# Attention scores from two heads' high and low parts in one stationary block, ScalarE's logarithm and exponential as the guess for the norms, and another order at the end of phase one

## The chip, the cores and the metric

One NeuronCore of one Trainium2 chip. The metric is the device time of one execution in microseconds (us). The kernel before takes 1956.1 us (median of 3 runs, 1955.55 to 1956.96).

## The reference

The kernel computes a gated cross-attention layer and a gated mixture of experts over 4096 tokens (2 batches of 2048) of width 512, all in float32:

```python
def layer(x, ctx):
    a = x + tanh(g_xattn) * attention(layernorm(x), ctx)       # 16 heads of 32, 128 keys per batch
    return a + tanh(g_ffn) * experts(layernorm(a))             # 16 experts, top 2, width 2048
# attention: q, k, v = linear(query), linear(ctx), linear(ctx); softmax(q k^T / sqrt(32)) v; linear
# experts: logits = x @ router_w.T + router_b; top 2, gates = softmax of the two;
#          each expert takes at most 640 rows, in the order of the tokens; gelu(x w1 + b1) w2 + b2
```

The layer norms take the mean and variance of each row and multiply by 1 / sqrt(variance + 1e-5).

## The kernel before, in words

A product in full precision is made of three matmuls in the faster type float32r: a number is split into a high part (what float32r keeps) and a low part (the rest), and high*high + high*low + low*high is summed in PSUM (`product`, L942 to L948). ScalarE writes the high parts, VectorE the low ones (the value less its high part), both reading the PSUM bank that TensorE filled.

**Phase one** (to about 495 us) goes through the tokens in 8 groups of 512 (g = 0 to 7, four tiles of 128 rows). It is a software pipeline: iteration g does the scores and the softmax of group g, the output projection of g - 1, the router of g - 2 and the norm, the turning and the query products of g + 1. An iteration has 8 half tiles (j = 0 to 7, in this document "slots"), one for each tile and each half of the 16 heads. The order of the work on every engine is written out in two tables: `SLOTS` (L75: what uses one of the two ring banks of PSUM; q = query product of a chunk of 4 heads, x2T and xT = turning a normed tile, pv = probabilities times values, O = output projection, lt, lg and rt = router) and `SIDE` (L87: VectorE's small work; "x" norms of the next group, "p" and "r" norms of the first and last two tiles after attention, "c" and "t" the choice of experts and the places of the rows in their tables). Each slot is, on TensorE: first uses, turning the probabilities of half tile j - 2 (`turn_probs`, L1006), middle uses, `scores` of half tile j (L991), last uses. On ScalarE: high parts, the exponentials of half tile j (L753, 8 instructions, each waits for VectorE's `row_max`, L1456). On VectorE: low parts, side work, reciprocals of the row sums, `row_max`. GpSimd multiplies the probabilities by the reciprocals (L645) before TensorE turns them. A ring bank is taken again only when the low part of what lay in it has been written (`take`, L950, on `work_drained`), and the scores of slot 0 wait for the second query chunk, those of slot 4 for the last.

`scores` multiplies, for each of the 2 chunks of a half tile, the block-diagonal keys of 4 heads (`kbd_h`, `kbd_l`: 128 rows, 4 times 128 columns, of which head n has rows 32n to 32n + 31 filled in its own columns) by `qT_h` and `qT_l`: three matmuls of 512 columns, six in a slot, 384 in all.

A norm's 1 / sqrt is `root_seed` (L1405, four VectorE instructions that make a guess by integer arithmetic) and three times `root_round` (L1416, a Newton step of three dependent instructions). It is used once a group for x (4 values a partition), and twice for the rows after attention (2 values each); at the start and at the end of phase one once for 4 values.

**Before the first iteration** ScalarE copies the high keys into the diagonal (L821, four instructions), writes the high part of the first query chunk (L825), two tanh (L827, L828), the second chunk (L744), and the high part of the output weights (L831).

**The end of phase one** (L1179 to L1209) is written out by hand: the last contexts, the last turned tiles of group 6, `end_output` (the projection of group 7 in two parts of six matmuls a tile), then for group 7 the residual (L1732), statistics, norm (L1757), turning, router blocks (L1159, over all 512 tokens), logits (L1166), choice and counts. VectorE's `place` (L1530, five parts) computes where the rows of a group go; part 4 writes `dest` and `entry` and raises `entry_ready`. GpSimd's queue then issues 8 small indirect DMAs for a group (`scatter`, L637) into the table of the experts' rows. `entry` is free again when all scatters of the group before are through (`entry_free`, L662 to L664; GpSimd itself waits for that, and nothing behind it on its queue starts before). Group 7 has buffers of its own (`last_dest`, `last_entry`). After the last scatter the table is read back and the first expert's rows are gathered; TensorE stands still until they come.

**Phase two** (from about 520 us) computes the 16 experts one after another, with TensorE busy nearly all the time. Each expert begins with one small Gelu on ScalarE into `spare` (L921), ahead of which a table of activation functions is loaded.

Of the kernel before, what the change touches and what calls it, by code (L numbers as in the profile page):

```python
# [98 lines left out]
SIDE_LINKS = {"stats": 1, "mean": 1, "seed": 3, "root": 3, "norm": 0, "v": 0,  # L99
# [99 lines left out]
def build(nc, x, ctxT, gx, gf, wqT, bq, wkT, bk, wvT, bv, woT, bo, rwT, rb, w1, b1, w2, b2, out):  # L199
# [4 lines left out]
    with ctx:  # L204
# [16 lines left out]
        with ExitStack() as one:  # L221
# [33 lines left out]
            qT_h = sb("qT_h", [P, DC, GT], F32R)  # L255
            qT_l = sb("qT_l", [P, DC, GT], F32R)
# [10 lines left out]
            ve = sb("ve", [P, TPG])  # L267
            nhv = sb("neg_half_var", [P, TPG])
            nt = sb("newton", [P, TPG])
# [30 lines left out]
        with ExitStack() as two:  # L300
# [19 lines left out]
            spare = sb("spare", [P, 1])  # L320
# [39 lines left out]
        xn_ready = sem("xn_ready")  # L360
        work_filled = [sem(f"work_filled{b}") for b in range(RING)]
# [81 lines left out]
        X2T_BANK = {(G - 2, 2): 4, (G - 2, 3): 5, (G - 1, 0): 4, (G - 1, 1): 5, (G - 1, 2): 6, (G - 1, 3): 7}  # L443
        X2T_COUNT = {use: i + 1 for i, use in enumerate(X2T_BANK)}
        BLOCK_BANK = {G - 2: 4, G - 1: 0}
        LOGIT_BANK = {G - 2: 5, G - 1: 1}
        COUNT_BANK = {G - 2: 5, G - 1: 2}
# [35 lines left out]
        def kbd_blocks(kbd, n):  # L483

            return kbd[n * DH:(n + 1) * DH, :].rearrange("p (b c h k) -> p b c h k", b=BATCH, c=DC, h=HQ)[:, :, :, n, :]
# [124 lines left out]
        def _(pool):  # L610
# [20 lines left out]
            def add_bo(g):  # L631
                pool.wait_ge(xr_loaded, 16 * g + 16)
                pool.tensor_tensor(xr[:], xr[:], bo_sb[:, None, :].broadcast_to([P, TPG, D]), ALU.add)\
                    .then_inc(xr_ready, 1)
# [14 lines left out]
            def step(g):  # L649
                w = Work(g)  # L650
                for j in range(NHALF):
                    if j >= 1 and w.has(0):
                        softmax_norm(g, j - 1)
                    if j == 0 and w.has(1):
# [3 lines left out]
                        add_bo(g - 1)  # L658
                    if 1 <= j < 1 + TPG and w.has(3):
                        scatter(g - 3, j - 1)  # L660
                    if j == 6 and w.has(3):
# [11 lines left out]
            for t in range(TPG):  # L673
                scatter(G - 1, t, last_dest, last_entry)
# [44 lines left out]
        def _(act):  # L719
# [9 lines left out]
            for c in range(2):  # L729
                key_hi(c)  # L730
# [1171 lines left out]
```

## Time and profile before

| | |
|---|---|
| median of 3 runs | 1956.1 us |
| the profiled execution | 1956.03 us, of which the span is 1954.3 us |
| mean granted TensorE clock | 0.978 of full speed |
| TensorE busy | 1837.4 us (94% of the span), 9682 matmuls |
| VectorE busy | 1225.2 us (63%), 3245 instructions |
| ScalarE busy | 1135.1 us (58%), 2439 instructions |
| GpSimd busy | 489.0 us (25%) |
| chain that ended last | TensorE 82%, VectorE 9%, issue 4%, ScalarE 2% |
| longest wait of TensorE | 27.2 us, for the first gathered rows of phase two (L1216) |

The profile is of one execution. PE is TensorE, DVE VectorE, ACT ScalarE, POOL GpSimd. Times of the trace are counted from the start of the span. In the timeline a line gives the start, the duration, the engine, the line of the program, the instruction, what it writes and reads, and in square brackets how long the engine stood idle ahead of it and what ended that. Neighbouring instructions overlap, so what one of them costs in a stream is the distance from its start to the next one's start, not its duration.

### The profile page before, as it was taken

The page shows a single profiled execution, that of the slowest core. Times are in us where ns is not written, and L with a number is a line of the kernel's source. Part 1 is how long each engine was busy: PE and PEld are TensorE (multiplying, and loading weights), DVE is VectorE, ACT ScalarE, POOL GpSimd, SP SyncE. Part 2 cuts the span into 40 slices and gives each one's busy share as a digit, 9 for nine tenths or more (in the row PEclk, how much of TensorE's full clock was granted, in tenths as well). Part 3 has the DMA queues.
Part 4 walks back from the last instruction along what each step waited for, and adds up shares of the span by engine and source line. Part 5 has one row for each costly group of instructions (what it writes and reads, how often), then busy time and mean ns, then how long its engine had stood idle before and what let it go on. Part 6 is the DMA issues. An engine that isn't in the chain of part 4 may idle for free.

```text
span 1954.3 us, 31185 instructions
## 1 busy us (share of the span) xinstructions
PE 1837.4 (94%) x9682; PEld 1557.1 (80%) x9683; DVE 1225.2 (63%) x3245; ACT 1135.1 (58%) x2439; POOL 489.0 (25%) x351
## 2 busy tenths in 40 slices
PE   7899999996499999999999999999999999999996
PEld 5677777774397889889988988888888888998895
DVE  8678888875366644774485468565656556448643
ACT  5777777772265544764475467665555555448543
POOL 2434445554403030321033021211303031103301
PEclk9999999997599999999999999999999999999998
DMA  6022222113335242553165244543525253426512
GB/s 232 28 81 87 86 86 75 65 61 128 99 129 146 108 124 86 145 162 113 64 188 149 81 112 162 166 137 133 148 93 160 86 151 102 123 86 187 149 61 27
DMA packets 84087, 225.06 MB, mean 115 GB/s; under 512 B 12674, under 2 KB 13314, under 8 KB 84051
## 3 DMA queue, kind: packets, MB, share of 16 engines
q1 hardware_dynamic: 63138, 181.18, 26.5%
q0 software_dynamic: 20912, 43.42, 10.7%
q8 instruction: 20, 0.33, 0.1%
q14 instruction: 17, 0.13, 0.0%
HBM read 184.04 MB, written 40.52 MB: 115 GB/s over the span
## 4 chain that ended last, share of the span: by engine, by line
PE 82%; DVE 9%; issue 4%; ACT 2%; POOL 1%; DMA 1%; DVEq 0%; SPq 0%; POOLq 0%; ACTq 0%
PE banks L945 14%; PE banks L947 14%; PE banks L946 14%; PE banks L1262 10%; PE banks L1263 10%; PE banks L1264 10%; PE banks L1216 2%; PE banks L1010 2%; PE banks L1247 1%; PE banks L1248 1%; ACT prob L753 1%; PE banks L1022 1%; DVE stats L1396 1%; DVE nmax L1459 1%; DVE y_w L1825 1%
## 5 line engine op out<-in xcount | busy, mean ns | idle before, releaser
L1799 DVE TENSOR_TENSOR h_l<-h_f,h_h 128x768 fp32r<-128x768 f32 (+2 forms) x272 | 247.1, 911 | 549.5 <-ACT h_h L901 548.8
L900 ACT ACTIVATE h_f<-banks,b_cur 128x768 f32<-128x768 f32 (+2 forms) x272 | 235.4, 866 | 459.4 <-PE banks L947 459.1
L945 PE MATMUL banks<-xT_h,w_h 128*128 128x384 f32 (+4 forms) x1344 | 445.2, 331 | 7.9 <-issue 6.5
L947 PE MATMUL banks<-xT_h,w_l 128*128 128x384 f32 (+4 forms) x1344 | 444.0, 330 | 0.0
L946 PE MATMUL banks<-xT_l,w_h 128*128 128x384 f32 (+4 forms) x1344 | 443.4, 330 | 0.0
L709 POOL DMA_INDIRECT out_rows<-y_w,tab_cur x80 | 142.0, 1775 | 976.7 <-DVE y_w L1825 962.1
L1262 PE MATMUL banks<-w_h,h_h 128*128 128x512 f32 x896 | 354.9, 396 | 7.2 <-DVE h_l L1799 6.9
L1263 PE MATMUL banks<-w_l,h_h 128*128 128x512 f32 x896 | 351.1, 392 | 0.0
L1264 PE MATMUL banks<-w_h,h_l 128*128 128x512 f32 x896 | 349.8, 390 | 0.0
L945 PEld LDWEIGHTS banks<-xT_h,w_h 128*128 128x128 f32 x1344 | 254.8, 190 | 34.5 <-DVE xT_l L1790 7.9
L946 PEld LDWEIGHTS banks<-xT_l,w_h 128*128 128x128 f32 x1344 | 254.7, 190 | 16.8
L947 PEld LDWEIGHTS banks<-xT_h,w_l 128*128 128x128 f32 x1344 | 254.9, 190 | 10.5
L890 ACT ACTIVATE w_h<-raw_w 128x512 fp32r<-128x512 f32 x258 | 162.9, 631 | 130.5 <-PE banks L1264 96.7
L901 ACT ACTIVATE h_h<-banks,b_cur 128x768 fp32r<-128x768 f32 (+2 forms) x272 | 233.2, 858 | 0.0
L753 ACT ACTIVATE prob<-banks,nmax 128x128 f32<-128x128 f32 x512 | 179.8, 379 | 46.0 <-DVE nmax L1459 45.5
L1262 PEld LDWEIGHTS banks<-w_h,h_h 128*128 128x128 f32 x896 | 168.6, 188 | 39.0 <-DVE h_l L1799 8.4
L1264 PEld LDWEIGHTS banks<-w_h,h_l 128*128 128x128 f32 x896 | 168.4, 188 | 36.6
L1263 PEld LDWEIGHTS banks<-w_l,h_h 128*128 128x128 f32 x896 | 168.9, 188 | 27.7
L1784 DVE TENSOR_TENSOR w_l<-raw_w,w_h 128x512 fp32r<-128x512 f32 x258 | 176.6, 685 | 8.9 <-ACT w_h L890 8.3
L645 POOL TENSOR_TENSOR prob<-prob,rinv 128x1024 f32<-128x1024 f32 x64 | 121.3, 1896 | 240.2 <-DVE rinv L1467 240.2
L1778 DVE TENSOR_TENSOR w_l<-raw_w,w_h 128x512 fp32r<-128x512 f32 x258 | 176.2, 683 | 0.2 <-ACT w_h L878 0.2
L878 ACT ACTIVATE w_h<-raw_w 128x512 fp32r<-128x512 f32 x258 | 162.7, 631 | 8.4 <-DVEq L1772 8.4
(207 smaller groups left out, 2614.2 us busy)
## 6 DMA issues: line engine op xcount, KB each, us to landing
raw_w<-in_w SPq DMA_DIRECT2D x258, 512.0 KB, 4.1
out_rows<-x SPq DMA_DIRECT2D x33, 256.0 KB, 3.0
xr<-in_x SPq DMA_DIRECT2D x8, 1024.0 KB, 8.1
x_sb<-in_x SPq DMA_DIRECT2D x7, 1024.0 KB, 6.1
xn_rows<-xn SPq DMA_DIRECT2D x28, 256.0 KB, 2.2
b_sb<-in_b SPq DMA_DIRECT2D x16, 256.0 KB, 10.5
xg<-xn_rows,tab_next POOLq DMA_INDIRECT x85, 3.9
xn_rows<-x SPq DMA_DIRECT2D x5, 256.0 KB, 3.3
```

What stands on the lines that cost most here:

```text
L753: ins = act.activation(prob[:, j % 2, h, :], psum[:, 2 * (j % 2) + bank, (h % HQ) * KEYS:(h % HQ + 1) * KEYS], ACT.Exp, bias=nmax[:, j % 2 ...
L900: act.activation(h_f[:, u % 2, cols], h_filling(u)[:, cols], ACT.Gelu, bias=bias)
L901: return act.activation(h_h[:, u % 2, cols], h_filling(u)[:, cols], ACT.Gelu, bias=bias)
L945: pe.matmul(dst, ah, bh, start=(i == 0), stop=False)
L946: pe.matmul(dst, ah, bl, start=False, stop=False)
L947: ins = pe.matmul(dst, al, bh, start=False, stop=(i == n - 1))
L1262: pe.matmul(y, hh, wh, start=first, stop=False, skip_group_check=not first)
L1263: pe.matmul(y, hh, wl, start=False, stop=False, skip_group_check=not first)
L1264: ins = pe.matmul(y, hl, wh, start=False, stop=True, skip_group_check=not first)
L1778: dve.tensor_tensor(w1_l[:, n], raw1[:, r, n * D:(n + 1) * D].rearrange("p (c n) -> p c n", c=DC), f32(w1_h[:, n]), ALU.subtract).then_inc ...
L1784: dve.tensor_tensor(w2_l[:, n], raw2[:, r, n * D:(n + 1) * D], f32(w2_h[:, n]), ALU.subtract).then_inc(w2_split, 1)
L1799: return dve.tensor_tensor(h_l[:, u % 2, cols], h_f[:, u % 2, cols], f32(h_h[:, u % 2, cols]), ALU.subtract)
```

## The change

Three things change together.

**Scores.** `qT_h` and `qT_l` become one tile `qT` with two blocks a chunk. Block a holds, in its own 64 rows (two heads), the high parts, and in the other 64 rows the low parts of the same two heads. `kbd_h` is filled a second time, two heads further on (`(n + 2) % HQ`), so that one matmul of 256 columns gives high*high + low*high for two heads; a second one with `kbd_l`, filled as before, adds high*low. A slot has 8 matmuls of 256 columns for 6 of 512. The high part of a query chunk takes ScalarE two instructions of 64 partitions for one of 128, the low part takes VectorE two for one.

**Norms.** VectorE writes minus half the variance (one instruction, `root_half`), ScalarE takes a logarithm and an exponential of it (`root_seed`, at the end of slots 1, 4 and 6, behind the exponentials), and VectorE makes one Newton step (`root_round`) for three. Both functions have to lie in one table, so the tables are now loaded by hand: one at the start, two around the tanh, one for Gelu at the end of phase one. The small Gelu at the head of each expert goes.

**End of phase one.** The last parts of group 5's `place` come after VectorE's norms; the output projection is issued chunk by chunk, with the chunks that are ready ahead of the last turned probabilities; group 6's `place` comes as a whole behind the last norm, and its scatter takes `last_dest`/`last_entry`, group 7's takes `dest`/`entry`, for which only group 5's scatters have to be through; the router of group 7 goes tile by tile; GpSimd adds the output bias in two halves.

```diff
 SIDE = [
     (["x stats 0"], ["x stats 1"], ["x stats 2", "x stats 3"]),
-    (["x mean"], ["x seed", "x root 0"], ["x root 1", "x root 2", "x norm 0"]),
-    ([], ["x norm 1"], []),
+    (["x mean"], ["x half"], []),
+    (["x root", "x norm 0"], ["x norm 1"], []),
     (["p stats 0"], ["c 0"], ["x norm 2", "c 1", "v"]),
-    (["p stats 1", "c 2"], ["x norm 3", "p mean"], ["p seed", "t 0"]),
-    (["r stats 2", "p root 0"], ["p root 1", "p root 2"], ["p norm 0", "p norm 1"]),
-    (["r stats 3"], ["r mean", "r seed"], ["t 1"]),
-    (["r root 0", "t 2"], ["r root 1", "r root 2", "t 3", "r norm 2", "r norm 3"], ["t 4"]),
+    (["p stats 1", "c 2"], ["x norm 3", "p mean"], ["p half", "t 0"]),
+    (["r stats 2"], ["p root"], ["p norm 0", "p norm 1"]),
+    (["r stats 3"], ["r mean", "r half"], ["t 1"]),
+    (["r root", "t 2"], ["t 3", "r norm 2", "r norm 3"], ["t 4"]),
 ]
...
-                    if j == 6 and w.has(3):
+                    if j == 6 and w.has(3) and not (isinstance(g, int) and g == G + 1):
                         pool.wait_ge(scattered, (g - 2) * (16 * 2 * TPG))
                         pool.sem_inc(entry_free, 1)
...
-                scatter(G - 1, t, last_dest, last_entry)
+                scatter(G - 1, t)
...
-            act.activation(tgx[:], ones[:, 0:1], ACT.Tanh)
+            act.preload_act_table_set("natural_log_exp_and_others")
+
+            def root_seed(what, count, to, a, b):
+                act.wait_ge(var_halved[what], count)
+                act.activation(log_var[:, a:b], nhv[:, a:b], ACT.Ln, scale=-2.0).then_inc(log_taken[what], 1)
+                act.wait_ge(log_taken[what], count)
+                act.activation(to[1][:, a:b], log_var[:, a:b], ACT.Exp, scale=-0.5).then_inc(root_seeded[what], 1)
...
+            def query_high(c, src):
+                for a in range(2):
+                    own = halves(a)
+                    ins = act.activation(qT[own, c, a, :], src[own, :], ACT.Identity, bias=bq_sb[own, c:c + 1])
+                ins.then_inc(q_hi, 1)
...
             for n in range(HQ):
-                ins = act.activation(kbd_blocks(kbd_h, n), k_rows(k_high, n), ACT.Copy)
-            ins.then_inc(kbd_h_ready, 1)
+                act.activation(kbd_blocks(kbd_h, n, n), k_rows(k_high, n), ACT.Copy)
             act.wait_ge(bq_scaled, 1)
             act.wait_ge(first_query_filled, 1)
-            act.activation(qT_h[:, 0, :], psum[:, QUERY_BANK, :], ACT.Identity, bias=bq_sb[:, 0:1]).then_inc(q_hi, 1)
+            query_high(0, psum[:, QUERY_BANK, :])
+            for n in range(HQ):
+                ins = act.activation(kbd_blocks(kbd_h, n, (n + 2) % HQ), k_rows(k_high, n), ACT.Copy)
+            ins.then_inc(kbd_h_ready, 1)
             act.wait_ge(gates_loaded, 16 * 2)
+            act.preload_act_table_set("exp_and_others")
             act.activation(tgx[:], gates_in[:, 0:1], ACT.Tanh).then_inc(tanh_done, 1)
             act.activation(tgf[:], gates_in[:, 1:2], ACT.Tanh).then_inc(tanh_done, 1)
+            act.preload_act_table_set("natural_log_exp_and_others")
             query_hi(w, 1)
...
-                act.activation(spare[:], b1_cur[:, 0:1], ACT.Gelu)
...
-                    off = (g // GPB) * (DC * HQ * KEYS) + c * HQ * KEYS
-                    kh, kl = (k[:, bass.ds(off, HQ * KEYS)] for k in (kbd_h, kbd_l))
-                    ins = product(psum[:, 2 * (j % 2) + n, :], [(qT_h[:, c, ts], qT_l[:, c, ts], kh, kl)])
+                    for a in range(2):
+                        off = (g // GPB) * (DC * HQ * KEYS) + (c * HQ + 2 * a) * KEYS
+                        dst = psum[:, 2 * (j % 2) + n, 2 * a * KEYS:2 * (a + 1) * KEYS]
+                        pe.matmul(dst, qT[:, c, a, ts], kbd_h[:, bass.ds(off, 2 * KEYS)], start=True, stop=False)
+                        ins = pe.matmul(dst, qT[:, c, a, ts], kbd_l[:, bass.ds(off, 2 * KEYS)], start=False, stop=True)
...
             turn_probs(G - 1, NHALF - 2)
             end_rows(G - 2, 2)
+            for t in range(2):
+                end_output(t, 0)
+            pe.wait_ge(exp_done, NHALF * G)
+            for t in range(2, TPG):
+                end_output(t, 0)
             pe.wait_ge(end_context_drained, 1)
             end_rows(G - 2, 3)
-            end_output(0, 0)
-            end_output(1, 0)
-            end_blocks(G - 2)
-            pe.wait_ge(exp_done, NHALF * G)
-            end_output(2, 0)
-            end_logits(G - 2)
-            end_output(3, 0)
+            for t in range(2):
+                end_output(t, 1)
             turn_probs(G - 1, NHALF - 1)
+            end_blocks()
             end_context(2)
             end_context(3)
+            end_logits()
+            for t in range(2, TPG):
+                end_output(t, 1)
+            pe.wait_ge(end_context_drained, DC - 1)
+            for t in range(TPG):
+                end_output(t, 2)
+                end_output(t, 3)
...
+            def query_low(c, src):
+                for a in range(2):
+                    own = halves(a)
+                    ins = dve.scalar_tensor_tensor(out=qT[halves(1 - a), c, a, :], in0=src[own, :],
+                                                   scalar=bq_sb[own, c:c + 1], in1=f32(qT[own, c, a, :]),
+                                                   op0=ALU.add, op1=ALU.subtract)
+                return ins
...
-            for part in range(2, 5):
-                place(None, G - 2, part)
+            end_counts(G - 2)
+            for part in range(5):
+                place(None, G - 2, part, last_dest, last_entry)
             end_logits(G - 1)
             end_counts(G - 1)
             for part in range(5):
-                place(None, G - 1, part, last_dest, last_entry)
+                place(None, G - 1, part)
```

## Rows read from the trace of the kernel before

**Rows 1.** Windows: span, then busy PE, PEld, DVE, ACT, POOL, clock, DMA share, GB/s.

```profile
301.00:355.60 54.60, 51.98 (x299) 39.43 (x298) 45.47 (x147) 40.52 (x158) 27.97 (x18) 1.00 0.23 77
464.00:480.00 16.00, 9.51 (x44) 7.80 (x48) 14.02 (x60) 2.39 (x4) 0.65 (x1) 0.81 0.41 148
```

**Rows 2.** Waits of the trace from 301 to 355 us: us, times, longest.

```profile
PE banks L1045 <- DVE oT_l L1453: 1.5, 1, 1.5
...
PE banks L1022 <- DVE qT_l L1447: 0.3, 1, 0.3
```

**Rows 3.** Timeline of TensorE, scores of slot 7 and a context behind slot 1.

```profile
335.53 0.48 PE L945 MATMUL banks<-kbd_h,qT_h 128*128 x1
...
337.00 0.40 PE L945 MATMUL banks<-xnT_h,wq_h 128*128 128x512 f32 x1
...
352.35 1.07 PE L1022 MATMUL banks<-probT,v_cur 128*32 128x512 f32 x8
```

**Rows 4.** Timeline of TensorE in an expert: twelve matmuls of 256 columns, first and next.

```profile
902.41 0.28 PE L945 MATMUL banks<-xT_h,w_h 128*128 128x256 f32 x1
...
903.84 0.40 PE L1262 MATMUL banks<-w_h,h_h 128*128 128x512 f32 x1
```

**Rows 5.** Timeline of ScalarE in slot 7.

```profile
334.80 0.74 ACT L744 ACTIVATE qT_h<-banks,bq_sb 128x512 fp32r<-128x512 f32 x1
335.37 1.09 ACT L763 ACTIVATE probT<-banks 128x1024 f32<-128x1024 f32 x1
```

**Rows 6.** Timeline of VectorE in slots 7 and 1.

```profile
335.57 0.75 DVE L1447 SCALAR_TENSOR_TENSOR qT_l<-banks,bq_sb,qT_h 128x512 fp32r<-128x512 f32 x1 [1.66 <-ACT qT_h L744]
336.24 0.15 DVE L1420 TENSOR_TENSOR newton<-x_rstd 128x2 f32<-128x2 f32 x1
...
351.03 0.75 DVE L1447 SCALAR_TENSOR_TENSOR qT_l<-banks,bq_sb,qT_h 128x512 fp32r<-128x512 f32 x1 [1.24 <-ACT qT_h L744]
```

**Rows 7.** Timeline of ScalarE at the start.

```profile
0.88 1.28 ACT L721 ACT_TABLE_LOAD   x1 [0.88 <-PEq L1892]
...
19.83 3.20 ACT L821 ACTIVATE kbd_h<-oT_h 32x1024 fp32r<-32x1024 f32 x3
...
26.93 0.69 ACT L744 ACTIVATE qT_h<-banks,bq_sb 128x512 fp32r<-128x512 f32 x1 [1.79 <-PE banks L947]
27.52 1.91 ACT L831 ACTIVATE wo_h<-probT 128x2048 fp32r<-128x2048 f32 x1
```

**Rows 8.** Timeline of TensorE at the end of phase one.

```profile
442.86 1.09 PE L1010 MATMUL banks<-ident,prob 128*128 128x128 f32 x8
...
448.03 1.12 PE L1156 MATMUL banks<-ident,xn 128*128 128x128 f32 x4 [1.71 <-DVE oT_l L1715]
...
449.80 0.63 PE L1148 MATMUL banks<-wo_h,oT_l 128*128 128x512 f32 x1
...
469.50 0.39 PE L1148 MATMUL banks<-wo_h,oT_l 128*128 128x512 f32 x1
```

**Rows 9.** Timeline of VectorE at the end of phase one.

```profile
472.43 0.17 DVE L1409 TENSOR_SCALAR ve<-x_mean_var 128x4 f32<-128x4 f32 x1
...
474.88 1.91 DVE L1428 TENSOR_SCALAR x_sb<-xr,x_mean_var,x_rstd 128x512 f32<-128x512 f32 x4
...
484.51 0.22 DVE L1721 TENSOR_TENSOR logits<-banks,rb_sb 128x64 f32<-128x64 f32 x1 [4.88 <-PE banks L1169]
...
488.32 0.29 DVE L1729 COPY counts<-banks 128x128 f32<-128x128 f32 x1 [1.21 <-PE banks L1177]
...
493.28 0.16 DVE L1580 TENSOR_SCALAR trash_f<-trash_f 128x8 f32<-128x8 f32 x1
```

**Rows 10.** Timeline of GpSimd at the end of phase one.

```profile
480.44 0.97 POOL L639 DMA_INDIRECT slot_table<-entry,dest  x1 [15.79 <-DVE trash_f L1580]
...
489.34 0.96 POOL L639 DMA_INDIRECT slot_table<-entry,dest  x1 [0.30 <-issue]
496.78 0.97 POOL L639 DMA_INDIRECT slot_table<-last_entry,last_dest  x1 [6.48 <-DMA slot_table<-entry,dest]
```

More of the change, by code:

```diff
@@ L360, in build @@
         xn_ready = sem("xn_ready")
+        var_halved = {what: sem(f"var_halved_{what}") for what in ("x", "p", "r", "end")}
+        log_taken = {what: sem(f"log_taken_{what}") for what in ("x", "p", "r", "end")}
+        root_seeded = {what: sem(f"root_seeded_{what}") for what in ("x", "p", "r", "end")}
         work_filled = [sem(f"work_filled{b}") for b in range(RING)]
@@ L810, in step @@
                         exps(g, j, 1)
+                    if j in SEED_STEP and w.has(SIDE_LAG[SEED_STEP[j]]):
+                        what = SEED_STEP[j]
+                        to, a, b = {"x": (x_mv, 0, TPG), "p": (pair_mv, 0, 2), "r": (pair_mv, 2, 4)}[what]
+                        root_seed(what, g - SIDE_LAG[what] + 1, to, a, b)
             w = Work(-1)
@@ L866, in _ @@
             end_gate(G - 2)
-            for t in range(TPG):
+            root_seed("end", 1, pair_mv, 0, TPG)
+            for t in range(3):
                 end_rows(G - 1, t)
-            end_blocks(G - 1)
+            last_blocks(0)
+            end_rows(G - 1, 3)
+            for t in range(1, TPG):
+                last_blocks(t)
             end_gate(G - 1)
+            act.preload_act_table_set("gelu_and_others")
             act.drain().then_inc(phase1_done, 1)
@@ L1601, in piece @@
                         row_means(to, a, b)
-                    elif rest[0] == "seed":
-                        root_seed(to, a, b)
+                    elif rest[0] == "half":
+                        root_half(what, to, a, b)
                     elif rest[0] == "root":
-                        root_round(to, a, b)
+                        root_round(what, g - lag + 1, to, a, b)
                     else:
@@ L1621, in drain, with step @@
                     take_counts(w)
-            def step(g, links):
+            def step(g, links, hold=False):
                 steps.enter(links)
@@ L1643, in step @@
                     for name in after_max:
-                        piece(w, g, name)
+                        if not hold or name not in HELD:
+                            piece(w, g, name)
                     for u in after:
@@ L1665, in _ @@
             row_means(x_mv, 0, TPG)
-            root_seed(x_mv, 0, TPG)
-            for _ in range(3):
-                root_round(x_mv, 0, TPG)
+            root_half("x", x_mv, 0, TPG)
+            root_round("x", 1, x_mv, 0, TPG)
             for t in range(TPG):
@@ L1692, in _ @@
             dve.wait_ge(q_hi, 1)
-            dve.scalar_tensor_tensor(out=qT_l[:, 0, :], in0=psum[:, QUERY_BANK, :], scalar=bq_sb[:, 0:1],
-                                     in1=f32(qT_h[:, 0, :]), op0=ALU.add, op1=ALU.subtract)
+            query_low(0, psum[:, QUERY_BANK, :])
             query_weights_lo(2, 3)
@@ L1707, in _ @@
             base += links_of(LOOP[0]) * (LOOP[1] - LOOP[0])
-            for g in range(LOOP[1], G):
+            for g in range(LOOP[1], G - 1):
                 step(g, base)
                 base += links_of(g)
-            steps.enter(base)
+            step(G - 1, base, hold=True)
             def end_context(c):
```

170 lines of the change are left out of this document (98 added, 72 removed).

## The prediction

> **What bounds the kernel now.** I read the page first, then the windows of phase one, the waits inside one iteration, and the timeline of each engine at the start, in one iteration and at the end. Phase two is bound by TensorE; the change takes from it only a small Gelu and its table load, on ScalarE ahead of each expert, where ScalarE then still waits for TensorE. I count nothing there. So three stretches of phase one decide.
>
> One iteration takes some 54.2 us (the window of [rows 1] is a little longer), and TensorE is busy in 51.98 of 54.60. But VectorE is busy in 45.47 and ScalarE in 40.52, and where TensorE does wait, it waits for low parts from VectorE: 1.5 us ahead of the router blocks, 0.3 ahead of a context, because a query chunk's low part isn't out [rows 2]. TensorE has the most work, and the two others are close behind it. At the end of phase one it is otherwise: TensorE is busy in 9.51 of 16 us, at a clock of 0.81 [rows 1], and a chain of single steps runs from the last output matmul to GpSimd's last scatter.
>
> **Scores, on TensorE.** Six matmuls of 512 columns take 335.53 to 337.00, 1.47 us [rows 3]. Twelve of 256 columns, each with a block of its own to load, take 902.41 to 903.84, so 0.119 each [rows 4]. Eight are 0.95, and I add 0.08 for the fill that the first one of a slot shows: 1.03. That is 0.44 a slot, 3.5 an iteration. If a matmul of 256 columns took here what one of 512 does, a slot would be 0.5 longer instead; [rows 4] are the same instruction and I take their value.
>
> **Query parts, on ScalarE and VectorE.** A high part takes ScalarE 0.57 to the next start (334.80 to 335.37 [rows 5]), a low part VectorE 0.67 (335.57 to 336.24 [rows 6]). Do two halves of 64 partitions cost twice that, or once? The key copy works on 32 partitions and takes 3.20 for three, 1.07 each [rows 7], the copy of 128 partitions with as many elements a partition takes 1.09 [rows 5]: the partitions make no difference. So a chunk's drain is 0.57 + 0.67 = 1.24 longer (bounds 0 and 1.24; I take 1.24).
>
> TensorE takes the bank of a query product again soon, and meets this three times an iteration. In slot 7 the low part is out at 336.32 and TensorE wants the bank at 337.00 [rows 3, 6]: 0.7 in hand. Now TensorE comes 0.44 earlier, the drain is 1.24 longer, and the logarithm and exponential stand ahead of the high part on ScalarE (0.3, an estimate from two dependent instructions with 0.1 to 0.2 each): a new wait of 1.3. In slot 0 there is a wait already [rows 2]; the drain's 1.24 and the 0.44 add to it, and about 0.8 goes because VectorE's second and third Newton steps no longer stand ahead: +0.9. Behind slot 1 the low part is out at 351.78 and the context starts at 352.35 [rows 3, 6]: 0.57 in hand, so a wait of 1.1 to 1.2.
>
> **Norms.** Each of the three uses in an iteration loses 9 VectorE instructions of some 0.2, 5.4 us in all, and the four low halves give 2.7 back. Newton steps are placed behind waits that ScalarE has met by then. But they weren't on TensorE's path except ahead of the router blocks, and that low part now waits for its high part, behind the exponentials of slot 1, which themselves are later by the two halves of the last query chunk: the 1.5 us stay. In slots 3 to 5 VectorE loses almost nothing, it is already later than TensorE there, and two slots' gain (0.9) goes into waits for it.
>
> The iteration: waits +1.3 + 0.9 + 1.2 + 0.9 = 4.3 against 3.5 saved, 0.7 to 0.8 longer. Seven times that is 5.1, less 0.8 for the last group, which has no queries behind it: **+4.3 us**. Bounds: if the drain cost nothing more, the 3.5 stay less 0.9, so 18 us faster in seven; if each wait is 0.3 larger than I worked out, 6 slower still.
>
> **Start.** Before the second query chunk's high part ScalarE gets: a second half of the first chunk (0.6), four more key copies (4.3), two table loads of 1.28 [rows 7]. That is 7.5, of which 1.8 is idle today (the wait ahead of 26.93): +5.7. The first scores need that chunk's low part. The high part of the output weights, 1.9, is hidden today under a query product (27.52 to 29.43 [rows 7]) and now stands in front of the third chunk, whose low part is ahead of the first row maxima on VectorE: with the second halves +7.1. The fourth chunk's halves stand between the first exponentials and the first reciprocals: +8.4. The first group runs on this softmax chain, TensorE waits for it, so nothing takes it back but one shorter score step: **+8.0 us** (bounds 5.7 and 9.5). The table load's row shows 1.28 and the next instruction right behind it. The Trainium skill, ScalarE: Activation LUTs, section What ACT_TABLE_LOAD costs, adds a drain of about 1.38 us to every switch; by that the start would be 2.8 later and the sum +0.5.
>
> **End of phase one.** After the turning at 442.86 [rows 8] TensorE's remaining work up to the last output matmul is 48 output matmuls of 0.23 (11.0), two turnings of probabilities and two of rows (2.6), contexts 1.9, blocks and logits 1.8: about 17.3, and in the new order little of it has to wait, because 18 output matmuls and more are ready whenever a low part isn't. So it ends at 460.3 instead of 469.9 [rows 8]. Today's order waits four times for 0.9 to 1.7 and runs 11 matmuls at the lower clock level (0.63 for 0.39 [rows 8]). Then statistics, unchanged. Guess and Newton steps take 472.43 to 474.88, 2.45 [rows 9]; now one instruction, two on ScalarE with their hops, and three: 1.4. The last norm ends at 466.15 instead of 476.8, 10.6 earlier. Behind it: counts and all of `place` 5.1 (488.32 to 493.44 [rows 9]), 0.8 to the first scatter, eight scatters of 0.96 + 0.30 [rows 10], 10.2: GpSimd is free at 482.2. Group 7's entries come at 480.8: its logits can be taken at 472, as VectorE is done with group 6, and from there it is 8.9 (484.51 to 493.44 [rows 9]). They are in time, so GpSimd starts the last scatters at 482.2 instead of 496.78 [rows 10]: **-14.6 us** (bounds -11 and -17). Of that some 2.5 is that it no longer waits for group 6's scatters to land (6.48 of idle). If the cover (TensorE's ready output matmuls) is gone, the old waits come back, 3 us.
>
> **Sum.** +8.0 + 4.3 - 14.6 = -2.3 against the profiled 1956.03 (the median is 0.1 above): 1953.8 us. Some 0.2%, or 3.9 us, is what a measurement of this kernel tells from no change; this lies within it.
>
> **Rivals.**
>
> *VectorE's relief counts.* With 2.7 us less work an iteration VectorE is no longer behind in slots 2 to 6, the 1.5 us wait ahead of the router blocks and the 0.9 go, and the iteration gets 1 to 1.5 shorter than today. For it: VectorE's busy share [rows 1] is the highest of the two helpers. Against: the order, in which most of the relief lies where it is waiting anyway. Seven times -1.2 is -8.4; with start and end -15, 1941 us. Chance 0.25.
>
> *The clock falls in the repeated part.* TensorE then has four waits of 1.2 to 1.7 in slots 7 to 2. At the end of phase one it stands idle for 1.71 ahead of 448.03 [rows 8], and as long once more shortly before; of the output matmuls that follow 11 run at the level of 1.2 GHz (0.63 us instead of 0.39 [rows 8]), about 2.2 us lost. From three such falls on, the kernel is slower than before by more than 0.2%; at one an iteration it is +15, 1968 us. Against: today's waits of 1.5 don't do it (clock 1.00 [rows 1]). Chance 0.22, with the case that the waits are just longer than worked out, which ends there too.
>
> *The short matmuls are not short.* If loading the block sets the pace, a slot gains nothing and the waits stay: some 20 us slower than the forecast, 1974. Against: [rows 4]. Chance 0.05.
>
> **How the numbers follow.** Forecast as worked out 0.48, with a range of its own from 1947 to 1959: 0.33 of it within 0.2%, 0.15 faster. Faster in all 0.15 + 0.25 = 0.40, same 0.33, slower 0.22 + 0.05 = 0.27. The range 1940 to 1966 holds the forecast, most of the first rival and half of the second.
>
> **What would show it.** Scores as groups of 256 columns starting 0.12 apart; TensorE waiting for `qT` at the second query product of slot 7 and at both contexts after it, 1 us or more each; an iteration near 55 us; the first exponential near 40 us instead of 33; the last scatters from about 494 us by the new trace's own count (482 plus the 12 gained by start and iterations). It is wrong if the iteration is shorter than 53.5 or longer than 56, if the first exponential is before 37, or if the last scatters wait for entries, not for GpSimd's queue.

## The result, and the profile of the kernel after

The changed kernel takes 1982.4 us (median; 1980.8 to 1984.8) where the kernel before took 1956.0 on the same chips: ratio 1.0133, 95% interval 1.0120 to 1.0145. It is 26.4 us slower and lies outside the predicted range. The profiled execution has a span of 1983.0 us against 1954.3, so there are 28.7 us to find in the trace; I had forecast -2.3. (The profiled execution is the slowest of four, which is why 28.7 is more than 26.4.)

VectorE's first reduction to row maxima in each slot gives a ruler for phase one, and GpSimd's scatters and gathers give one for its end. All numbers are starts, in us, of one profiled execution each; "group" is from one group's slot 0 to the next one's.

| | before | after | difference |
|---|---|---|---|
| first row maxima | 31.8 | 40.7 | +8.9 |
| group 0 | 46.7 | 52.4 | +5.7 |
| group 1 | 50.8 | 54.3 | +3.4 |
| group 3 (granted clock 0.97 after, 1.00 before) | 54.2 | 58.5 | +4.3 |
| group 4, 5 | 54.15 | 56.95 | +2.8 each |
| last row maxima | 441.1 | 475.7 | +34.6 |
| from there to the last scatter | 64.6 | 52.1 | -12.5 |
| last scatter to first gather | 6.1 | 7.8 | +1.6 |
| first gather to the fourth expert | 305.5 | 310.3 | +4.8 |

Start and group 0 together cost 14.6, the other groups 20.0. The end gives back 10.9 by the first gather, and the first experts lose nearly 5. Behind the fourth expert the distance stays within 1 us of 28.7.

TensorE's waits in two iterations (us in total, times, longest), after:

```profile
PE banks L1070 <- DVE qT_high_over_low L1517: 6.5, 4, 1.6
PE banks L1093 <- DVE oT_l L1528: 3.5, 2, 1.8
PE banks L991 <- DVE qT_high_over_low L1517: 2.9, 2, 1.4
PE banks L991 <- DVE xnT_l L1511: 1.5, 2, 0.8
PE banks L1108 <- DVE chosen L1603: 1.4, 2, 0.7
PE banks L1058 <- POOL prob L654: 1.1, 2, 0.6
```

An iteration now waits three times for a query chunk, 1.4, 1.6 and 1.6 us. Before it waited once, for 0.3 [rows 2]. Next the scores and one drain, on TensorE, ScalarE and VectorE, in slot 7:

```profile
363.34 0.36 PE L1050 MATMUL banks<-kbd_h,qT_high_over_low 128*128 x1
363.54 0.28 PE L1051 MATMUL banks<-kbd_l,qT_high_over_low 128*128 x1
...
364.25 0.28 PE L1051 MATMUL banks<-kbd_l,qT_high_over_low 128*128 x1
365.96 0.50 PE L991 MATMUL banks<-xnT_h,wq_h 128*128 128x512 f32 x1 [1.44 <-DVE qT_high_over_low L1517]
```

```profile
363.00 1.36 ACT L769 ACTIVATE qT_high_over_low<-banks,bq_sb 64x512 fp32r<-64x512 f32 x2
364.38 1.02 ACT L792 ACTIVATE probT<-banks 128x1024 f32<-128x1024 f32 x1
```

```profile
364.39 1.51 DVE L1517 SCALAR_TENSOR_TENSOR qT_high_over_low<-banks,bq_sb,qT_high_over_low 64x512 fp32r<-64x512 f32 x2 [3.04 <-ACT qT_high_over_low L769]
365.94 0.16 DVE L1489 TENSOR_TENSOR newton<-x_rstd 128x2 f32<-128x2 f32 x1
```

The eight short matmuls run from 363.34 to about 364.37, the 1.03 us that I had worked out. But a pair of halves takes ScalarE 1.38 to its next start and VectorE 1.55, where a whole chunk took 0.57 and 0.67 [rows 5, 6]. The drain is 1.69 longer, beyond the upper bound of 1.24: **the two halves don't overlap at all**, while a whole chunk overlaps with the instruction behind it.

### The profile page after: what moved, and what is told of

It reads as the page before. It is cut to its first block, busy times and chain, and to the rows that moved or that the text cites. A ratio compares the mean times of both kernels' runs of the same rounds, so it can differ in the third digit from the quotient of the medians.

```text
span 1983.0 us, 31277 instructions
## 1 busy us (share of the span) xinstructions
PE 1817.8 (92%) x9834; PEld 1557.7 (79%) x9835; DVE 1227.4 (62%) x3068; ACT 1151.4 (58%) x2494; POOL 489.7 (25%) x352
## 4 chain that ended last, share of the span: by engine, by line
PE 75%; DVE 9%; ACT 9%; issue 5%; POOL 1%; DMA 1%; DVEq 0%; ACTq 0%; SPq 0%; POOLq 0%
PE banks L991 12%; PE banks L993 12%; PE banks L992 12%; PE banks L1336 10%; PE banks L1337 10%; PE banks L1338 10%; ACT prob L782 5%; DVE nmax L1534 2%; PE banks L1290 2%; DVE qT_high_over_low L1517 1%; PE banks L1321 1%; PE banks L1322 1%; ACT qT_high_over_low L769 1%; PE banks L1058 1%; DVE stats L1470 1%
## 5 line engine op out<-in xcount | busy, mean ns | idle before, releaser
L991 PE MATMUL banks<-xT_h,w_h 128*128 128x384 f32 (+4 forms) x1344 | 445.6, 332 | 12.5 <-issue 10.8
```

The costliest lines, as they stand in the source:

```text
L991: pe.matmul(dst, ah, bh, start=(i == 0), stop=False)
```

## The experiments

The table gives what all of them left in phase one, in the same measures. "Steady" is one of groups 2 to 5 at the full granted clock; "end" is from the last row maxima to the last scatter. Ratios are to the kernel before on the same chip.

| kernel | ratio [interval] | first maxima | group 0 | steady | end |
|---|---|---|---|---|---|
| before | 1 | 31.8 | 46.7 | 54.15 | 64.6 |
| after | 1.0133 [1.0120, 1.0145] | 40.7 | 52.4 | 56.95 | 52.1 |
| e1 | 0.9976 [0.9965, 0.9986] | 31.3 | 46.7 | 54.2 | 56.5 |
| e2 | 0.9964 [0.9952, 0.9977] | 32.75 | 46.8 | 53.6 | 51.75 |
| e3 | 1.0104 [1.0086, 1.0122] | 39.7 | 49.8 | 55.85 | 52.4 |
| e4 | 1.0171 [1.0154, 1.0188] | 33.5 | 52.6 | 58.5 | 65.0 |
| e5 | 1.0014 [1.0004, 1.0024] | 31.6 | 49.0 | 54.55 | 63.0 |
| e6 | 1.0111 [1.0094, 1.0128] | 36.7 | 51.5 | 56.9 | 51.7 |
| e7 | 1.0161 [1.0142, 1.0179] | 37.0 | 53.6 | 57.85 | 56.9 |
| e8 | not comparable, see there | 37.3 | 46.6 | 51.95 | 52.5 |
| e9 | 1.0098 [1.0083, 1.0114] | 37.5 | 49.8 | 55.85 | 52.3 |
| e10 | 0.9964 [0.9952, 0.9976] | 34.3 | 46.7 | 53.55 | 52.7 |
| e11 | 1.0037 [1.0026, 1.0049] | 31.95 | 49.6 | 54.9 | 64.8 |
| e12 | 1.0099 [1.0078, 1.0120] | 32.6 | 49.05 | 57.2 | 66.3 |

### The parts one by one: e1, e2, e7

**e1** is the kernel before with the new end of phase one alone. Against the changed kernel it takes back the scores (as in e2) and the norms (as in e7).

> The kernel before with the reordered end of phase one alone: the old scores, the old query drains and the three Newton steps on VectorE stay. Theory (the end was worth what it showed, the loss is elsewhere): the last norm guess keeps its 2.4 us instead of 1.4, so about 12 us faster than before, 1942 to 1946 us, ratio 0.994; the first row maxima at 31.8 us and an iteration of 54.15 us as before; last scatters start near 485. Rival (the end gains only because the scores and norms are new as well, or it costs phase two its 5 us): ratio above 0.997, and the distance from the last scatter to the second expert's rows is 5 us longer than before.

**e2** is the changed kernel without its scores, and so with four key copies at the start instead of eight:

```
-                    for a in range(2):
-                        pe.matmul(dst, qT[:, c, a, ts], kbd_h[...], start=True, stop=False)
-                        ins = pe.matmul(dst, qT[:, c, a, ts], kbd_l[...], start=False, stop=True)
+                    ins = product(psum[:, 2 * (j % 2) + n, :], [(qT_h[:, c, ts], qT_l[:, c, ts], kh, kl)])
...
-                for a in range(2):
-                    ins = act.activation(qT[own, c, a, :], src[own, :], ...)
+                act.activation(qT_h[:, c, :], src, ACT.Identity, bias=bq_sb[:, c:c + 1]).then_inc(q_hi, 1)
```

> The changed kernel without its scores: the old block of four heads, query chunks drained by one instruction each, four key copies instead of eight; ScalarE's guess for the norms and the new end stay. Theory (the scores with their drains are what loses; the guess costs only its table loads at the start): first row maxima near 35.5 us, an iteration of 54.0 to 54.3, the end 13 us shorter, so 1944 to 1948 us, ratio 0.995. Rival (the guess on ScalarE is what delays the high parts, TensorE waits for the query chunk of slot 7): an iteration of 55 us or more and 1955 us or more. For phase two: if the 5 us lost in its first experts belong to the guess (table loads, other code on ScalarE), they are lost here too.

**e7** is the changed kernel without ScalarE's guess:

```
-                    elif rest[0] == "half":
-                        root_half(what, to, a, b)
+                    elif rest[0] == "seed":
+                        root_seed(to, a, b)
```

> The changed kernel without ScalarE's guess: the new scores, halves, key copies and the new end stay, the seeds and three Newton steps are back on VectorE, the table loads are gone. Theory (the halves make the drain longer; the guess is nearly neutral in the repeated part because what it takes from VectorE about pays for what it puts on ScalarE): an iteration of 57 to 58.5, as VectorE gets its 5.4 us back on top of the halves; the start 2.8 us earlier than in the changed kernel; 1985 to 1992 us, ratio 1.015 to 1.018. Rival (the logarithm and exponential ahead of the high parts are what TensorE waits for): the iteration falls to 55.5 or less and the kernel is at 1970 us or below.

e1 is faster by 0.24%, 4.6 us in the medians, not the 12 that I expected. Its last scatter is 8.1 us earlier, counted from the last row maxima, but 1.9 go on the way to the first gather and 3 more in the first expert. That is what the rival had said: above 0.997, with 5 us lost between the last scatter and the second expert. e2 comes to 0.9964, 1950.1 us, where I expected 1944 to 1948; the loss in the first experts is there too. Its first row maxima are earlier than expected (32.75 for 35.5), and its iteration is 53.6, shorter than before and than the 54.0 to 54.3 that I expected: the guess is worth 0.6 us an iteration and another 4.8 at the end, and costs 1.5 at the start. With the scores in place the guess is worth 0.9 an iteration (57.85 without, 56.95 with). So it doesn't delay the high parts enough to matter, and my theory for e7 held: 1.0161 inside 1.015 to 1.018. Only that kernel's start came 3.7 us earlier instead of 2.8. The scores with their drains are the loss: they take 0.9964 to 1.0133.

### What two halves cost: e4, e5

Both start from the kernel before and touch only the repeated query drains:

```
+                for a in range(2):
+                    own = slice(a * (P // 2), (a + 1) * (P // 2))
+                    ins = act.activation(qT_h[own, c, :], wbank(w.bank("q", c))[own, :], ...)
...
+                    ins = dve.scalar_tensor_tensor(out=qT_l[own, c, :], in0=wbank(w.bank("q", c))[own, :], ...)
```

and in **e5** the same with 256 of the 512 columns, on all 128 partitions.

> The kernel before with one thing else: each query chunk's high and low part in the repeated steps is taken by two instructions of 64 partitions instead of one of 128, into the same places; scores, norms, start and end as before. It computes the same. Theory (two instructions on different partitions do not run side by side; each costs more than half of nothing: 64 partitions take as long as 128, and the second begins when the first ends): the pair takes 1.36 to 1.38 on ScalarE and 1.51 on VectorE instead of 0.57 and 0.67 from one start to the next, the drain is 1.7 longer, the two waits of TensorE for a query chunk get about 1.2 and 0.8 us longer, an iteration 1.0 to 3 us longer: ratio 1.004 to 1.011. Rival (the drain is not what TensorE waits for in the changed kernel): under 0.3 us an iteration, ratio under 1.001.

> The kernel before with the same two drains in two halves of 256 columns instead of 64 partitions, to tell what the second instruction costs by itself. Theory (the time is a fixed part for each instruction and a part for its columns, the partitions are free): the pair takes about 0.25 more than the single one (ScalarE 0.8, VectorE 0.9), the drain is some 0.5 longer, and an iteration is 0 to 0.7 us longer: ratio 1.000 to 1.003, well below that of the halves of partitions. Rival (each extra instruction costs the same whatever its shape): the ratio is that of the halves of partitions.

The low parts on VectorE, first e4, then e5, each with the next start:

```profile
302.45 1.51 DVE L1452 SCALAR_TENSOR_TENSOR qT_l<-banks,bq_sb,qT_h 64x512 fp32r<-64x512 f32 x2 [2.29 <-ACT qT_h L746]
304.00 0.16 DVE L1423 TENSOR_TENSOR newton<-x_rstd 128x2 f32<-128x2 f32 x1
```

```profile
300.24 0.88 DVE L1452 SCALAR_TENSOR_TENSOR qT_l<-banks,bq_sb,qT_h 128x256 fp32r<-128x256 f32 x2 [1.40 <-ACT qT_h L746]
301.03 0.37 DVE L1405 BATCH_NORM_AGGREGATE x_mean_var<-stats 128x2 f32<-128x6 f32 x4
```

On VectorE two halves of partitions take 1.55, two halves of columns 0.79, a whole chunk 0.67 [rows 6]. An additional instruction costs 0.12; one on another half of the partitions costs 0.88. The iteration follows: 54.55 with halved columns (1.0014, as expected), 58.5 with halved partitions, which is 1.0171 and worse than I expected (1.011 at most). The Trainium skill, VectorE: DVE Perf Modes, section Two Vector instructions with no wait between them, has a rule for this: an instruction that starts in another quadrant of 32 partitions than the last read or write of that memory is held until every earlier Vector instruction has finished. These rows agree (a half at partition 64 behind one at 0 is held, and so is what follows at 0; the columns' halves start in one quadrant and overlap).

e4 also shows that longer drains are enough for the loss of the first groups: group 0 takes 52.6 and group 1 54.25, as in the changed kernel (52.4 and 54.3). In group 0 the loss has two parts. From the row maxima of slots 0, 6 and 7 to the next ones it is 1.7, 0.9 and 1.7 longer, in e4 and in the changed kernel: TensorE has little work there, and row maxima, exponentials and drains follow each other. The other part is a lower granted clock. From the row maxima of slot 2 to those of slot 3, kernel before, changed kernel and e5 (columns as in [rows 1]):

```profile
43.14:47.78 4.64, 2.53 (x16) 2.21 (x17) 2.94 (x5) 3.44 (x17) 2.12 (x2) 1.00 0.00 0
53.89:59.72 5.83, 3.72 (x18) 3.73 (x19) 2.94 (x6) 3.93 (x17) 3.30 (x2) 0.61 0.00 0
43.20:49.88 6.68, 4.57 (x16) 3.89 (x17) 2.94 (x6) 3.93 (x17) 3.79 (x2) 0.57 0.00 0
```

TensorE is busy 1.2 and 2.0 us longer with nearly the same work, and the stretch is longer by as much. So e5, whose drains grew by 0.3 only, loses 2.3 in group 0, and 2.0 of them here.

### Chain or queue: e3, e11, e12

I took the high part and the low part as one chain at whose end TensorE waits. **e3** shortens that chain in the changed kernel without taking work away; **e11** and **e12** lengthen it in the kernel before on one engine alone.

```
-                ins.then_inc(q_hi, 1)
+                    act.activation(qT[own, c, a, :], ...).then_inc(q_hi, 1)
...
                 for a in range(2):
                     own = halves(a)
+                    dve.wait_ge(q_hi, 2 * n + a - 1)
```

> The changed kernel with one thing else: ScalarE signals each half of a query chunk's high part, and VectorE's low half begins behind the first of them instead of behind both. The instructions and their order are the same. Theory (the two halves run one after the other on both engines, the drain is 1.7 us longer, and TensorE waits for its end at three places of an iteration): the chain gets 0.6 to 0.7 us shorter, an iteration 1.5 to 2.0 us shorter (55.0 to 55.5 instead of 56.9), the start 1.5 us, together 12 to 15 us faster than the changed kernel, near 1969 us, ratio to before 1.006 to 1.008. Rival (the engines' whole load sets the pace, not the length of the chain): nothing is saved, as the busy times are the same; 1980 to 1984 us.

e11 is e4's first half of the diff (ScalarE), e12 its second (VectorE).

> The kernel before with only ScalarE's high part of each query chunk in two instructions of 64 partitions; VectorE's low part stays one instruction. With both split an iteration took 58.5 us instead of 54.2 (+4.3). Theory (TensorE waits for the end of the chain high part, low part, with 0.6 to 0.7 us in hand at two of three places): +0.8 on the chain costs about 0.1 to 0.2 at each of those two, 0.8 where it already waits, and 0 to 0.5 elsewhere: an iteration +1.0 to 1.8 us, ratio 1.003 to 1.007. Rival (each split costs its share of the engine's load, in proportion): high and low each half of the 4.3, and equal.

> The kernel before with only VectorE's low part of each query chunk in two instructions of 64 partitions; ScalarE's high part stays one instruction. Theory (as for the high part alone: the chain counts, not which engine it is on): an iteration +1.0 to 1.8 us, and the two single splits together well below the 4.3 us of both, because the time in hand is used up once by each: their sum 2.0 to 3.6. Rival (VectorE, the busier of the two helpers, carries the loss): the low split alone costs 3 us or more an iteration, the high split alone under 1.

My theory fell here, and the rival of e12 held. The high halves alone add 0.75 an iteration, the low halves alone 3.0. The rival had said under 1 and 3 or more. Together that is 3.75 of the 4.3 that both cost. TensorE's waits in one iteration, e11, then e12:

```profile
PE banks L1048 <- DVE oT_l L1456: 1.5, 1, 1.5
PE banks L1025 <- ACT probT L766: 0.4, 1, 0.4
PE banks L1041 <- DVE qT_l L1450: 0.3, 1, 0.3
PE banks L1025 <- DVE qT_l L1450: 0.3, 1, 0.3
```

```profile
PE banks L1022 <- DVE qT_l L1449: 1.7, 2, 1.2
PE banks L1045 <- DVE oT_l L1456: 1.5, 1, 1.5
PE banks L1038 <- DVE qT_l L1449: 1.1, 1, 1.1
```

VectorE's timeline in slots 7 and 0 of e12 shows why:

```profile
298.61 1.00 DVE L1428 TENSOR_SCALAR xn<-x,x_mean_var,x_rstd 128x512 f32<-128x512 f32 x2
299.52 1.51 DVE L1449 SCALAR_TENSOR_TENSOR qT_l<-banks,bq_sb,qT_h 64x512 fp32r<-64x512 f32 x2
301.06 0.17 DVE L1570 TENSOR_SCALAR den<-den 128x4 f32<-128x4 f32 x1
...
302.31 0.16 DVE L1583 TENSOR_SCALAR trash_f<-trash_f 128x8 f32<-128x8 f32 x1
302.75 1.51 DVE L1449 SCALAR_TENSOR_TENSOR qT_l<-banks,bq_sb,qT_h 64x512 fp32r<-64x512 f32 x2 [0.28 <-issue]
304.30 0.69 DVE L1396 BATCH_NORM_STATS2 stats<-x_sb 128x6 f32<-128x512 f32 x1
```

Two of the four low parts don't begin when their high part is out, but when VectorE reaches them in its own queue: no idle time ahead of 299.52, and 0.28 of issue ahead of 302.75. There a later high part costs nothing, and what is added on VectorE's queue counts almost in full: four low parts that are 0.88 longer make the iteration 3.0 longer, four high parts that are 0.81 longer make it 0.75 longer. In e11 the two low parts of this pair start 1.4 and 1.0 after their high halves are done (294.43 behind 293.00, 296.77 behind 295.78), so ScalarE's additional 0.81 disappears. Only the other two wait for ScalarE. That fits with e3, which gained a part only: signalling halves can help just those two. Its iteration was 55.85 at the full clock instead of 56.95, which is 1.1 and not 1.5 to 2.0. And in groups 1, 2, 4 and 5 the granted clock fell. A window with such a fall and one without:

```profile
149.00:206.00 57.00, 50.00 (x308) 39.53 (x308) 43.93 (x122) 43.69 (x165) 19.44 (x10) 0.97 0.21 75
206.00:263.00 57.00, 48.70 (x312) 38.56 (x316) 45.47 (x128) 45.00 (x166) 28.60 (x18) 1.00 0.22 74
```

(columns as in [rows 1]; e3). Groups 2, 4 and 5 took 57.3 to 57.4, 1.5 more than group 3 without a fall. The changed kernel had one such group, the 58.5 of the first table. In the medians e3 gained 4.7 us, by the two ratios some 5.7, not 12 to 15; that the falls took a part of the rest fits the groups' times, but only one execution of each was profiled.

### What the short scores are worth: e8

```
-                for a in range(2):
-                    own = halves(a)
-                    ins = act.activation(qT[own, c, a, :], src[own, :], ...)
-                ins.then_inc(q_hi, 1)
+                act.activation(qT[:, c, 0, :], src, ACT.Identity, bias=bq_sb[:, c:c + 1]).then_inc(q_hi, 1)
```

and the low part likewise into `qT[:, c, 1, :]`. The matmuls stay, but multiply the wrong pairs.

> The changed kernel, but a query chunk is taken by one high part and one low part of 128 partitions each, as before the change: all high parts lie in the first block and all low parts in the second, so the scores multiply the wrong pairs, while every matmul, its shape and its order stay. It measures what the short score slots are worth when the drains do not get longer. Theory (the halves' chain is the whole loss of the iterations, and the scores themselves are worth 0.44 a slot): an iteration of 50.5 to 51.8 instead of 56.9, no waits of TensorE for the query parts above 0.5 us; the start 3 to 4 us earlier than in the changed kernel; 1932 to 1945 us, ratio 0.988 to 0.994. Rival (behind the drains the softmax chain of VectorE, ScalarE and GpSimd is the next bound and takes the shorter slots back): an iteration of 53 us or more, and 1950 us or more.

```profile
PE banks L1090 <- DVE oT_l L1521: 4.6, 3, 1.8
PE banks L1105 <- DVE chosen L1596: 2.8, 4, 0.7
PE banks L988 <- DVE xnT_l L1508: 2.4, 3, 0.8
PE banks L1055 <- POOL prob L654: 1.5, 2, 0.8
```

These are TensorE's waits from 250 to 420 us. None is for a query part any more, and the iteration is 51.95, just above the range that I gave. So whole drains are worth 5.0 us an iteration, and the last row maxima come at 432.7 instead of 475.7. The scores are worth 1.6 an iteration (53.6 in e2), not the 3.5 that TensorE saves: low parts of the normalised rows, the counts and the router's context are late next. The whole time (1955.8 us) says nothing, since these scores send tokens to other experts: behind the tenth expert this execution is 17.6 us ahead of the kernel before, which would make some 1939 us, and of the next three experts one takes 7.5 us less and one 21.7 more than there.

### The start, and repairs: e6, e9, e10

```
-            for n in range(HQ):
-                ins = act.activation(kbd_blocks(kbd_h, n, (n + 2) % HQ), k_rows(k_high, n), ACT.Copy)
+                ins = pool.tensor_copy(kbd_blocks(kbd_h, n, (n + 2) % HQ), k_rows(k_high, n))
...
+            query_hi(w, 1)
             act.wait_ge(gates_loaded, 16 * 2)
```

> The changed kernel with a cheaper start: the four additional key copies are made by GpSimd, which is idle from 8 to 48 us there, and the second query chunk's high part is taken ahead of the gates' Tanh and its two table loads. Nothing is changed in the iterations. Theory (ScalarE's row of work ahead of the second query chunk sets the first row maxima): the second chunk's high part ends 7 us earlier, the first row maxima begin 4 to 6 us earlier than at 40.7, and that comes through to the end, as each later group is a constant distance behind: 4 to 6 us faster than the changed kernel, 1976 to 1979 us. Rival (the output weights' high part and the table loads, now ahead of the third chunk, take it back: the third chunk is what the first row maxima wait for): under 1.5 us is gained.

ScalarE's start, after:

```profile
26.49 4.26 ACT L859 ACTIVATE kbd_h<-oT_h 32x1024 fp32r<-32x1024 f32 x4
30.77 1.28 ACT L862 ACT_TABLE_LOAD   x1
...
32.38 1.28 ACT L865 ACT_TABLE_LOAD   x1
33.68 1.38 ACT L769 ACTIVATE qT_high_over_low<-banks,bq_sb 64x512 fp32r<-64x512 f32 x2
35.08 1.91 ACT L868 ACTIVATE wo_h<-probT 128x2048 fp32r<-128x2048 f32 x1
```

e6 has its first row maxima at 36.7, 4.0 earlier, and is 5.3 us faster in the medians (4.3 by the ratios), as expected. **e9** is e6 with e3's signals.

> The changed kernel with both repairs: the low halves start behind their own high half, and the start is relieved (four key copies on GpSimd, the second query chunk ahead of the Tanh). Theory (the two act at different places and add up; what the shorter waits give back in the iterations is partly taken by a lower granted clock, as an iteration takes 55.85 us at the full clock and 57.3 with a fall): first row maxima near 35.5 to 36.5, iterations of 55.8 to 57.4, 1971 to 1974 us, ratio 1.007 to 1.009. Rival (the clock falls in the former come from where the iterations happened to stand and are gone here): all iterations 55.8, 1965 to 1968 us.

The two add up in part at most: 1.0098 beside 1.0111 and 1.0104 (1976.65, 1977.1 and 1977.7 us), with intervals that overlap, and not the 1.007 to 1.009 that I expected. In the profiled execution the starts of groups 0 and 1 do keep both gains in part (87.3 for the second group's slot 0, against 88.2 and 89.45), groups 1, 2, 4 and 5 have the clock falls again (the last three take 57.35 to 57.4), and from the first gather on 4.7 us are lost in the experts, where e3 lost 2.2 and e6 1.1. Why is open. **e10** is e2 with the second query chunk ahead of the table loads.

> The changed kernel without its scores, and the second query chunk's high part ahead of the gates' Tanh with its two table loads. Theory (the table loads stood in front of that chunk for 1.5 us of the first row maxima, and everything behind is a constant distance later): row maxima start near 31.3 instead of 32.75, and the kernel is 1 to 1.5 us faster than without this, 1948.5 to 1949.5 us, ratio 0.9955 to 0.9965. Rival (the loads are as much in the way of the third chunk): no difference, 1950 us.

That brought nothing: the first row maxima came at 34.3, later than e2's 32.75, as the loads now stand in front of the third chunk. The rival was right. **e2 and e10 are the fastest versions with the whole computation: 1950.1 and 1950.9 us, both 0.36% under the kernel before.**

## Why the prediction was wrong

- **The step that failed is the cost of the query parts.** I took two half instructions at 0.57 and 0.67 each, the pitch of whole ones that overlap. They cost 0.69 and 0.78 each, so the drain got 1.69 longer instead of 1.24, and my bound of 1.24 was no bound. The row for it stood in [rows 7]: three key copies of 32 partitions in 3.20, 1.07 each, no overlap. I read from it only that partitions don't matter. With it the iteration came to 56.95, beyond the 56 that I had named as a sign of being wrong.
- **And that cost was followed as a chain instead of through VectorE's queue.** I had the three waits at the right places, as 1.3, 1.2 and 1.1 to 1.2; they are 1.4, 1.6 and 1.6. That is 0.9 or so of the 2.1 us between +0.7 and +2.8. Another 0.8 is in the waits next to them: the normalised rows' low part (0.8 for 0.2), the counts (0.7, new), the router blocks (1.8 for 1.5) and GpSimd's probabilities (0.6 for 0.5), 1.7 more where I had put 0.9 for slots 3 to 5. The last 0.4 stand in no wait of the trace.
- **The first groups.** I counted the start once, +8.0 (bounds 5.7 and 9.5), of which 7.1 ahead of the first row maxima. They came 8.9 later, but group 0 then lost another 5.7, 4.3 of them where the drains are on the path and 1.2 at the lower clock, and group 1 lost 3.4. e4 has both losses with nothing else changed than the drains.
- **Scores.** The slot is 1.03, as worked out. The repeated part as a whole was forecast at +4.3 and is +20.0 behind slot 0 of group 1.
- **Norms.** "Not on TensorE's path" was not quite right: 0.6 us an iteration of VectorE's relief does arrive (e1 to e2), the first rival's mechanism at half its size, with the wait ahead of the router blocks still there (1.8 in e2).
- **Table loads.** Each takes 1.28 and the next instruction starts at 1.30. The Trainium skill, ScalarE: Activation LUTs, section What ACT_TABLE_LOAD costs, adds a drain of some 1.38 to a switch; no such gap stands in these rows.
- **End of phase one**, forecast -14.6. From the turning to the last output matmul it is 18.07 (477.83 to 495.90) where it was 26.64 [rows 8], 8.6 less for a forecast 9.6; the guess takes 1.27 (498.84 to 500.11) for a forecast 1.4. GpSimd does its scatters without a pause, as worked out:

```profile
516.79 0.98 POOL L648 DMA_INDIRECT slot_table<-last_entry,last_dest  x1 [0.30 <-issue]
518.08 0.97 POOL L648 DMA_INDIRECT slot_table<-entry,dest  x1 [0.30 <-issue]
...
532.28 0.91 POOL L700 DMA_DIRECT2D tab_next<-slot_table  x1 [3.46 <-DMA slot_table<-entry,dest]
```

  From the last row maxima to the last group's first scatter it is 42.4 instead of 55.7, so 13.3 of the 14.6 came. At the last scatter 12.5 are left, as two in the row take longer, and the first gather follows the last issue by 1.6 more than before; I had counted the issues alone.
- **Phase two** was costed at nothing and lost 4.8. In the first expert TensorE now stands 3.35 us with nothing in the profile that it waits for, ahead of its first matmul of the code for this expert's number of tokens; before it waited 0.84 there, for VectorE. First after, then before:

```profile
549.03 0.68 PE L991 MATMUL banks<-xT_h,w_h 128*128 128x384 f32 x1 [3.35 <-issue]
```

```profile
522.65 0.68 PE L945 MATMUL banks<-xT_h,w_h 128*128 128x384 f32 x1 [0.84 <-DVE xT_l L1790]
```

  All kernels here with the new end have this wait of 2.9 to 4.1, except e7; no kernel with the old end has it. What it hangs on is open. Such waits of about 3 us stand at the second and third expert in nearly every kernel, before too. Of the 4.8 us, 2.0 are there by the second expert and 2.7 come in the third, where the wait is 4.31 instead of 3.13 and the granted clock is 0.89 over the 16 us around it (1.00 before).
- **Rival two** had the right sign with the wrong cause. In groups 1 to 6 the clock fell once, at 1.5 us, not in seven at 2.2. It carried the case "the waits are just longer than worked out", which is what happened, and its 1968 us ended at 1982. 

By place, of the 31.0 us between -2.3 and +28.7: start and group 0 6.6, the other groups 15.7, the end 3.7, phase two 4.8 to 5.

## What to carry to other kernels

Take the cost of an additional instruction from two that follow each other on the same partitions as the new ones will, from start to start. The pitch of whole instructions hides an overlap that halves of partitions don't have. Then follow each engine's own queue: where an engine reaches an instruction late anyway, its input may come later for nothing, and what is added on that engine counts almost in full (3.0 us for 3.5 here). A change in three parts should be timed in three: here two parts gained 0.36% and the third lost 1.7%.

## What the hardware showed that I had not expected

- ScalarE behaves like VectorE here: two Identity instructions on partitions 0 to 63 and 64 to 127 take 1.38 to the next start, against 0.57 for a whole one.
- Halving columns costs 0.12 us on VectorE, halving partitions 0.88.
- In groups 1 to 6 the granted clock fell to 0.97 in four groups of e3 and of e9, in one each of the changed kernel, of e7 and of e10, and in none of the other kernels, at some 1.5 us a time. e6 has the iterations of the changed kernel (56.9) and e10 those of e2 (53.6), so the length of the waits alone doesn't order these; on what it hangs is open.
